# Moving one chunk's transposes, the second half's gate scans and the constant products between attention and FFN of a decoder layer

## What was changed

Chunk 2's normalized transposes ("x2T", NT - 2) go ahead of the last outputs' ("oT", NT - 1), without the 16 constant products before them. The gate scans of half 1 leave the end of `BETWEEN` and stand beside FFN step 0; their last exponential gets an entry of its own ("floor") in step 1. The rest of half 1's mLSTM moves one step on, the expert logits of half 0 come first. In step 1 the next up product stands ahead of the step's entries, in step 7 behind the down product. The split of weight piece (1, 0) moves from the second head product to the first FFN transpose. Constant products: 26 fewer in all. The wait for the last context ("cT", NT - 1) stands behind its five constant products.

```diff
 BESIDE = {
-    0: [("rowT", 1), ("mB", 1, 0), ("qkm", 1, 0, 0), ("qkm", 1, 0, 1)],
-    1: [("z", 0), ("qkm", 1, 1, 0), ("qkm", 1, 1, 1), ("mB", 1, 1)],
-    2: [("zT", 0), ("hv", 1, 0), ("qkm", 1, 2, 0), ("qkm", 1, 2, 1)],
-    3: [("qkm", 1, 3, 0), ("qkm", 1, 3, 1), ("nh", 1, 0)],
-    4: [("hv", 1, 1)],
-    5: [("nh", 1, 1), ("ln3", 1)],
-    6: [("x3T", 2), ("x3T", 3), ("wR", 0)],
+    0: [("z", 0), ("scan", 1)],
+    1: [("floor", 1), ("rowT", 1), ("mB", 1, 0), ("qkm", 1, 0, 0), ("qkm", 1, 0, 1), ("zT", 0)],
+    2: [("qkm", 1, 1, 0), ("qkm", 1, 1, 1), ("mB", 1, 1)],
+    3: [("hv", 1, 0), ("qkm", 1, 2, 0), ("qkm", 1, 2, 1)],
+    4: [("qkm", 1, 3, 0), ("qkm", 1, 3, 1), ("nh", 1, 0)],
+    5: [("hv", 1, 1)],
+    6: [("nh", 1, 1), ("ln3", 1)],
+    7: [("x3T", 2), ("x3T", 3), ("wR", 0)],
-SPLIT_BESIDE = {("oT", NT - 1): (0, 2), ("cT", NT - 1): (0, 3), ("hv", 0, 1): (1, 0), ("x3T", 1): (1, 1)}
+SPLIT_BESIDE = {("oT", NT - 1): (0, 2), ("cT", NT - 1): (0, 3), ("x3T", 0): (1, 0), ("x3T", 1): (1, 1)}
-BETWEEN = [("oT", NT - 1), ("x2T", NT - 2), ("qkm", 0, 3, 0), ("cT", NT - 1), ("hv", 0, 0), ("proj", NT - 1), ("hv", 0, 1),
-           ("gate of context", 1), ("x2T", NT - 1), ("gate", 1), ("nh", 0, 0), ("nh", 0, 1), ("ln3", 0), ("x3T", 0), ("x3T", 1), ("scan", 1)]
+BETWEEN = [("x2T", NT - 2), ("oT", NT - 1), ("qkm", 0, 3, 0), ("cT", NT - 1), ("hv", 0, 0), ("proj", NT - 1), ("hv", 0, 1),
+           ("gate of context", 1), ("x2T", NT - 1), ("gate", 1), ("nh", 0, 0), ("nh", 0, 1), ("ln3", 0), ("x3T", 0), ("x3T", 1)]
+
+UP_FIRST, UP_LAST = 1, 7
-           ("x2T", NT - 2): 16, ("x2T", NT - 1): 16, ("x3T", 0): 28, ("x3T", 1): 5, ("up", 0): 6, ("rowT", 1): 13, ("x3T", 2): 13}
+           ("cT", NT - 1): 5, ("x2T", NT - 1): 12, ("x3T", 0): 31, ("up", 0): 6, ("rowT", 1): 4, ("x3T", 2): 13}
...
-                if name[0] == "scan":
+                if name[0] == "floor":
                     normalizer_floor(name[1])
...
             def turn_context(c):
-                if c >= 2:
-                    pe.wait_ge(c_ready, c - 1)
-                else:
+                if c < 2:
                     wait_evac(pe, "oT", c)
-                turn("cT", c, cc[:, :, :].rearrange("p h d -> p (h d)"))
+                turn("cT", c, cc[:, :, :].rearrange("p h d -> p (h d)"), (c_ready, c - 1) if c >= 2 else None)
...
             up(0)
             for n in range(len(FFN_STEPS)):
+                if n == UP_FIRST:
+                    up(n + 1)
                 for name in BESIDE.get(n, ()):
                     late(name)
-                if n + 1 < len(FFN_STEPS):
+                if n + 1 < len(FFN_STEPS) and n not in (UP_FIRST, UP_LAST):
                     up(n + 1)
                 down(n)
+                if n == UP_LAST:
+                    up(n + 1)
```

More of the change, by code:

```diff
@@ L205, in late_products @@
 def late_products(names):
-    names = [("gate", name[1]) if name[0] == "gate of context" else name for name in names if name[0] not in ("gate", "nh", "ln3", "scan")]
+    names = [("gate", name[1]) if name[0] == "gate of context" else name for name in names if name[0] not in ("gate", "nh", "ln3", "scan", "floor")]
     return [(name, late_bank(name)) for name in names]
@@ L230, in late_groups @@
     for n, (u, j) in enumerate(FFN_STEPS):
-        g.extend(late_products(BESIDE.get(n, ())))
-        if n + 1 < len(FFN_STEPS):
-            g.append((("up", n + 1), up_bank(n + 1)))
+        late_ones = late_products(BESIDE.get(n, ()))
+        next_up = [(("up", n + 1), up_bank(n + 1))] if n + 1 < len(FFN_STEPS) else []
+        g.extend(next_up + late_ones if n == UP_FIRST else late_ones + next_up)
         if j == 0:
```

## The program it belongs to

```python
x = x + attn(layernorm(x))             # 16 heads, local window 128 plus random features over the far past
x = x + mlstm(layernorm(x), ctx, ctx)  # 4 heads: gates, a cumulative sum and a cumulative maximum along the sequence,
                                       # C = (q k^T / 8) * D,  h = C v / (max(|sum C|, exp(-max_log_D)) + 1e-6), head norm
x = x + ffn(layernorm(x))              # 8 experts with sigmoid gates; 256 -> 1024 relu -> 256, weighted sum
```

```python
log_fg = jax.nn.log_sigmoid(fg)
cums = cumsum(log_fg)
log_D = cums[s] - cums[t] + ig[t]      # for t <= s
D = exp(log_D - max_t log_D)
```

## Where the time went without the edit

| | |
|---|---|
| time, median of 3 runs | 388.25 us (385.09 to 416.25) |
| time of the profiled execution | 388.21 us |
| its span, slowest core | 386.5 us (cores 380.3 to 386.5) |
| TensorE busy | 359.0 us, 93% |
| VectorE, ScalarE, GpSimd busy | 228.2, 206.7, 95.5 us |
| mean granted clock, slowest core | 0.969 |
| share of the chain that ended last | TensorE 69%, VectorE 11%, DMA 7%, ScalarE 5% |

### Its profile

How to read it: one execution, slowest core, us unless ns; L and a number is a source line. 1 busy time by engine, 2 the same in 40 slices (tenths; PEclk the granted TensorE clock), 3 DMA queues, 4 the chain that set the end, 5 groups by cost and what they waited for, 6 DMA issues and landing times.

```text
span 386.5 us, 6467 instructions; the slowest of 8 cores (380.3 to 386.5 us)
## 1 busy us (share of the span) xinstructions
PE 359.0 (93%) x2374; PEld 305.4 (79%) x2374; DVE 228.2 (59%) x498; ACT 206.7 (53%) x455; POOL 95.5 (25%) x134
## 2 busy tenths in 40 slices
PE   6987797979899889998999999999999999999995
PEld 4475575867776678787999889998898898989985
DVE  4587884586856853975476445664645526364423
ACT  4444666584664625234643456765675656656442
POOL 8522643174354454734421000000000000000000
PEclk9996898999899989998999999999999999999999
DMA  6288899575476110311300001533240413300001
GB/s 138 43 189 186 161 185 238 125 215 140 141 217 190 56 54 2 111 54 54 111 2 1 2 0 56 163 110 109 67 152 2 158 61 109 110 1 2 1 2 54
DMA packets 30737, 36.42 MB, mean 94 GB/s; under 512 B 7401, under 2 KB 26097, under 8 KB 30706
## 3 DMA queue, kind: packets, MB, share of 16 engines
q1 hardware_dynamic: 29872, 34.96, 34.0%
q10 hardware_dynamic: 834, 1.05, 1.0%
HBM read 29.19 MB, written 6.82 MB: 93 GB/s over the span
## 4 chain that ended last, share of the span: by engine, by line
PE 69%; DVE 11%; DMA 7%; ACT 5%; SPq 3%; issue 3%; POOL 2%; POOLq 0%; DVEq 0%
PE bankA L1799 10%; PE bankB L1819 7%; PE bankC L1819 6%; PE bankC L1799 6%; PE bankB L1799 6%; PE bankE L1819 4%; PE bankD L1819 4%; DMA split<-qk_dram 4%; PE bankC L1600 3%; PE bankE L1565 2%; PE bankD L1611 2%; PE bankD L1710 2%; PE bankB L1523 2%; PE bankA L1695 1%; DMA qk_dram<-qkhl 1%
## 5 line engine op out<-in xcount | busy, mean ns | idle before, releaser
L1473 DVE TENSOR_TENSOR hidr<-kf,hidr 128x512 fp32r<-128x512 f32 x64 | 44.5, 695 | 88.4 <-ACT kf L1027 88.2
L764 POOL TENSOR_TENSOR E<-E,GP 128x512 f32<-128x512 f32 (+1 forms) x32 | 37.3, 1171 | 52.5 <-DVE GP L1182 52.2
L1799 PE MATMUL bankA<-qkhl,split 128*128 128x512 f32 (+1 forms) x192 | 44.0, 367 | 0.0
L1025 ACT ACTIVATE hidr<-bankA,b1p 128x512 fp32r<-128x512 f32 (+1 forms) x32 | 20.3, 635 | 37.3 <-PE bankA L1799 37.3
L1799 PEld LDWEIGHTS bankA<-qkhl,split 128*128 128x128 f32 x192 | 31.3, 189 | 4.9 <-issue 0.3
L1819 PEld LDWEIGHTS bankB<-split,hidr 128*128 128x128 f32 x240 | 32.0, 189 | 3.4 <-DVE hidr L1473 1.4
L1819 PE MATMUL bankB<-split,hidr 128*128 128x256 f32 x240 | 33.9, 282 | 0.7 <-DVE hidr L1473 0.7
L1819 PE MATMUL bankC<-split,hidr 128*128 128x256 f32 x240 | 33.9, 282 | 0.0
L997 ACT ACTIVATE GP<-bankC 128x512 f32<-128x512 f32 (+1 forms) x32 | 17.5, 546 | 27.4 <-PE bankC L1600 27.2
L1819 PEld LDWEIGHTS bankC<-split,hidr 128*128 128x128 f32 x240 | 31.0, 191 | 0.1
L1799 PE MATMUL bankC<-qkhl,split 128*128 128x256 f32 (+1 forms) x144 | 29.0, 344 | 0.0
(11 more groups left out here) (324 smaller groups left out, 749.6 us busy)
## 6 DMA issues: line engine op xcount, KB each, us to landing
wraw<-in_w SPq DMA_DIRECT2D x16, 512.0 KB, 3.6
f_dram<-split SPq DMA_DIRECT2D x16, 256.0 KB, 3.4
split<-f_dram SPq DMA_DIRECT2D x16, 256.0 KB, 4.5
qk_tm<-in_w SPq DMA_DIRECT2D x8, 512.0 KB, 3.3
wqkv_sb<-in_w SPq DMA_DIRECT2D x8, 512.0 KB, 3.8
split<-qk_dram SPq DMA_DIRECT2D x16, 128.0 KB, 3.8
split<-f_dram SPq DMA_DIRECT2D x16, 128.0 KB, 4.7
qk_dram<-qkhl SPq DMA_DIRECT2D x2, 512.0 KB, 4.6
```

The lines of the kernel that those rows point to most:

```text
L764: nc.gpsimd.tensor_tensor(e, e, GW[:, u % 2, :, 0:slots(c), :], ALU.add).then_inc(p_ready, 1)
L1025: nc.scalar.activation(hidr[:, n % RING, 0, i * w:(i + 1) * w], bank("up", n)[:, i * w:(i + 1) * w], ACT.Relu, bias=b1p[:, e, k:k + 1])
L1473: nc.vector.tensor_tensor(hidr[:, n % RING, 1, :], hid[:, n % RING, :], hidr[:, n % RING, 0, :].bitcast(F32), ALU.subtract).then_inc(hid_s ...
L1799: ins = nc.tensor.matmul(dst[:, o:o + chunks * P], w1p[e % 2][w][:, c, k * P:(k + 1) * P], x3[s][:, c, tokens], start=m == 0, stop=m == le ...
```

## Forecast, written ahead of the run

TensorE, 93% busy, was taken as the bound, waiting on a serial VectorE chain where the change acts. Terms: +0.9 - 1.6 + 0.3 = -0.4 us, with returning clock about -1 us: 387.0 us, range 383.5 to 389.8.

## On the chip

The edit cost 1.2% of the run time.

The changed kernel takes 391.25 us (median; 390.55 to 392.4), beside 386.67 us of the kernel before in the same comparison: ratio 1.0118, 95% interval 1.0076 to 1.0161. It became about 4.6 us slower, where about 1 us faster was forecast.

The account below looks back on a forecast made before the run.

Parts of the forecast that it names:

- The mask comes about 1.0 us later: Opening: GpSimd's 3.04 us weight split starts 1.9 us later, moving product (0, 3, 0)'s diagonal mask from 153.94 to about 155.0 us.
- Leaving the head normalizations, the weight split gives 1.86 us: Head normalizations: piece (1, 0)'s split overlapped two, 1.34 and 2.25 us against 0.87 us; moving it gains 1.86 us.
- Constant products and the weight piece between the copies eat this gain; first hidden product up to 0.9 us later: Before the first FFN transpose: 31 constant products, three more, and piece (1, 0) between ScalarE's copies; up to 0.9 us later.
- Useful products fill the wait of the gate transposes, gain 1.6 us less 0.3 us of contention: Gate transposes: expert logits, a down and an up product fill 2.42 + 1.16 us, about 2 us left; perhaps 0.3 us contention.
- Some lost clock comes back: Whole kernel: some lost clock returns, taking the sum from -0.4 us to about -1 us in all.
- The rival named in the prediction: Opening and scans: mask late by the whole 3 us split, scans stretch, TensorE idles, clock falls; 391 us, no separate chance given.

## Afterwards

### Why the prediction was wrong

A gain of about 1 us was forecast; the kernel became about 4.6 us slower. The main cause stands beside the FFN steps, at two places where TensorE waits anew. At the beginning of half 1's mLSTM, the products moved into the old wait of the gate transposes brought more new waits than they filled: about 2.5 us at equal clock (estimate: 21.6 us less 2.9 us of moved work, against 17.8 us less 1.65 us that lost clock cost before), of which 0.9 us shows on the cores that no longer lose clock there. 1.5 us of it comes from the transposes of the expert logits, which stand right behind an mLSTM product that uses their bank: moved to a later place, ahead of half 1's first head product, they gave 1.5 us back, and the ratio went from 1.0118 to 1.0048. At the end of half 1's mLSTM, step 7 of the FFN costs 1.8 us more on every core (22.34 us, where before, less the moved work, it was 20.6 us). The front part alone, with the FFN's lists as before, took 1.0018 of the time before (0.9987 to 1.0049).

Point by point:

- **The mask comes about 1.0 us later.** Right: 0.94 us. ScalarE's high part had to wait for two transposes and their copy, and GpSimd's split of 2.9 us stands in its queue ahead of the mask.
- **Leaving the head normalizations, the weight split gives 1.86 us.** Right: the updates of 1.34 and 2.25 us take 0.87 us each now, 0.47 and 1.38 us less (1.85 us together). The Trainium skill, page "SBUF — State Buffer", section "Who interferes with whom", says that a VectorE instruction with two SBUF inputs contends with a GpSimd instruction that reads SBUF; the trace agrees, 1.34 and 2.25 us under GpSimd's split against 0.87 us without it.
- **Constant products and the weight piece between the copies eat this gain; first hidden product up to 0.9 us later.** Right in kind, at the better end: 0.3 us later, while the sum was made with 0.9 us. So this term erred on the safe side by 0.6 us, and the loss came in spite of it.
- **Useful products fill the wait of the gate transposes, gain 1.6 us less 0.3 us of contention.** This step failed. About 2 us of the old wait were left, near the forecast (0.86 us of constant products and 1.59 us of wait). But the forecast costed only this one wait and followed TensorE's queue no further. The first down product waits 1.0 us for VectorE, the transposes of the expert logits 1.24 us for their bank, the spread maximum 1.05 us for ScalarE: 3.3 us of new waits against the 1.1 us saved at the old one (core 2). While ScalarE waits for the transposes (1.57 us on core 2), its relus and decays wait behind them. The Trainium skill, page "PSUM — Partial Sum Buffer", section "Engine vs sequencer instructions", calls the queues of ScalarE, VectorE and GpSimd strictly first in, first out; the trace agrees, the relus of step 2, whose product ended at 173.8 us on core 2, start at 181.28 us, 1.1 us behind the start of those transposes' exponential, with a weight copy between, and TensorE's next wait is for the decay behind the relus.
- **Nothing was said of step 7.** This term was put at nothing without a reason, and it measured 1.8 us. Half 1's chain (head product, normalization, last transposes) moved one step on, but the first up product that needs its result stays in step 8. Before, one up and one down product of half 0 (2.9 us) stood between the last transposes and that product, and covered the copies and splits behind them. Now only a down product is left, and it waits 0.80 us itself, since VectorE does the normalization and an accumulation of 0.87 us ahead of its hidden values. With this accumulation moved behind the split of those hidden values, that wait went and 0.84 of the 1.8 us came back on all eight cores. Most of the other 0.9 us stands, on core 2, behind the expert logits of half 1: from there to the last product with b2 it takes 0.6 us more than before, and the next down product waits 0.35 us for its hidden values. The down product that stood between it and its own up product now stands ahead of both. This part is read from the order of the products and not tested by a run of its own, but with the old lists the whole 1.8 us is gone (23.46 us, 23.47 us before).
- **Some lost clock comes back.** True on five cores, false for the time. Before, every core lost 1.7 us of clock behind the gate transposes, worth about 1.65 us of time (with only the front part changed, the same products took 6.5 us with this loss and 4.85 us without); cores 2, 3, 5, 6 and 7 lost none after, which is more than the 0.6 us that the sum set for it and hides part of the new waits there. Core 0 lost 1.7 us, cores 1 and 4 3.4 us: core 4 had a granted clock of 0.50 (1.2 GHz) from 185 to 190 us, after 15 us in which TensorE was busy 11.3 us. The Trainium skill, page "TensorE: Matmul & The Clock Gate", section "What's actually happening", says that the throttled level is the default and that activity releases it; the trace agrees only in part: on core 4 the fall came after those waits, but five cores with nearly the same waits up to there kept the full clock. Against cores without loss this cost cores 0, 1 and 4 0.9 to 1.2 us, less than the lost clock, since slower products fill waits that are there anyway: on core 4 the spread maximum no longer waits (1.05 us on core 2), and the transposes of the expert logits wait 0.74 instead of 1.24 us. The time is that of the slowest core, and that is core 4.

The sum closes: +0.3 us in front, +0.9 us in the first steps (2.5 us less about 1.65 us of clock that came back), -0.1 us, +1.8 us at step 7 make 2.9 us on cores 2, 3 and 5; core 4 has 1.2 us more through its clock, 4.1 us by the parts and 4.0 us as measured from the copy of the last outputs to the end, and its span is 4.0 us longer than that of the slowest core before.

The rival named in the prediction (the mask late by a whole split of 3 us, the scans stretched, TensorE idle and its clock falling; 391 us) has the right time mostly by luck: TensorE did idle and its clock did fall on two cores, but the scans did not stretch (5.2 us, 5.3 us before), the mask was 0.94 us late, and the idling came from other waits.

### What to carry to other kernels

When products are moved into a wait, follow every queue to the next common point: which bank the moved product takes, who frees that bank, and what stands behind the moved entry on the engine that serves it. When a chain moves one step on while its consumer stays, the work that covered its latency is lost; count it at the consumer, not where the chain starts. Compare cores by parts between common events, since a part that is equal to 0.1 us on every core shows a fraction of a microsecond that the total time hides. Compare them at the same lost clock, too: where four of eight cores lost none, a cost of 0.9 us in the same stretch could not be seen in the time.

### What was not expected of the hardware

Cores with the same program and nearly the same waits lose different amounts of clock. After the change five cores lost nothing, one 1.7 us and two 3.4 us in the same 22 us; with the accumulation moved, two cores lost 5.1 us, one 3.4 us and five none. With the front part of the change alone, TensorE's waits in this stretch were the same on all eight cores (1.2 and 0.7 us), and four lost nothing, two 1.7 us and two 3.4 us. Before the change all eight lost 1.7 us. Each of these is one profiled execution. With the transposes of the expert logits moved to step 3, and 3.3 to 3.6 us of waits in the same part, seven of eight lost none.
